# A ViT tower on one core: the hand-written instruction lists of the tokenizer's tail, layer 1 and the attention in another order

## The diff under test

The order of steps is changed in four lists; no step of the computation is added, removed or altered. Fillers are moved, merged and put into other banks. The PE list has 52 fillers after it, 51 before.

```diff
 PE
             attend(9)
-            pe.wait_ge(s("masked"), 2 * STEPS)
             tokens_major(0)
             values(1)
-            keep_warm(4, 1)
+            pe.wait_ge(s("masked"), 2 * STEPS)
+            keep_warm(4, 2)
             local_proj(1)
             turn_x(0, 0)
-            keep_warm(4, 1)
             local_major(1)
...
             states(0)
+            keep_warm(4, 1)
+            global_spread(1)
             keep_warm(4, 2)
-            global_spread(1)
-            keep_warm(4, 1)
             mix(0)
             global_proj(1)
-            keep_warm(4, 1)
             tokens_major(1)
             pe.wait_ge(s("val_ready"), KC)
-            keep_warm(3, 5)
+            keep_warm(3, 6)
             turn_x(1, 0)
-            keep_warm(3, 1)
             turn_x(0, 1)
             ternary(0)
             val_in(1)
             gate_in(1)
             states(1)
-            pe.wait_ge(s("val_ready"), KC * G)
             turn_x(2, 0)
-            keep_warm(3, 1)
+            keep_warm(3, 2)
             latent_and_v(0)
             mix(1)
             head_products(0)
-            keep_warm(7, 2)
+            pe.wait_ge(s("val_ready"), KC * G)
+            keep_warm(7, 1)
             att_mask(0)
             att_scores(0)
             turn_x(1, 1)
-            keep_warm(7, 1)
+            keep_warm(3, 1)
             ternary(1)
-            keep_warm(7, 3)
             spread_att(0, 0)
             spread_att(0, 1)
+            keep_warm(0, 2)
             spread_att(0, 2)
-            keep_warm(7, 2)
             spread_att(0, 3)
             spread_att(0, 4)
             spread_att(0, 5)
-            keep_warm(7, 1)
             turn_x(2, 1)
-            keep_warm(7, 1)
+            keep_warm(0, 2)
             latent_and_v(1)
             head_products(1)
...
             latent_out(0)
-            keep_warm(3, 1)
+            keep_warm(3, 2)
             spread_att(1, 0)
...
             spread_att(1, 5)
-            keep_warm(3, 2)
+            keep_warm(3, 1)
+            keep_warm(3, 3)
             latent_out(1)
...
             turn_gate(1)
+            keep_warm(3, 3)
             keep_warm(3, 1)
             pe.wait_ge(s("halved"), 2 * G)
...
             pe.transpose(bank[4][:, 0:E8], cut_row, ident[0:E8, 0:E8]).then_inc(s("cut_turned"), 1)
-            keep_warm(3, 2)
+            keep_warm(3, 1)
 DVE
             ternary_weight()
+            global_shift(1)
             gates_out(0)
-            global_shift(1)
             global_norm(1)
...
             weigh(0, 1)
+            weigh(0, 2)
             sum_keys(0, 1)
-            weigh(0, 2)
             norm(2, 1)
+            sum_keys(0, 2)
             weigh(0, 3)
-            sum_keys(0, 2)
             weigh(0, 4)
+            sum_keys(0, 3)
             weigh(0, 5)
             latents_out(1)
-            sum_keys(0, 3)
+            heads_out(1)
             sum_keys(0, 4)
             sum_keys(0, 5)
-            heads_out(1)
             att_shift(1)
             att_norm(1)
             weigh(1, 0)
             weigh(1, 1)
+            sum_keys(1, 1)
             weigh(1, 2)
             weigh(1, 3)
-            sum_keys(1, 1)
             sum_keys(1, 2)
+            weigh(1, 4)
             sum_keys(1, 3)
-            weigh(1, 4)
             weigh(1, 5)
 ACT
             gates(1)
+            xT_out(2, 0)
             states_out(1)
-            xT_out(2, 0)
 POOL
             bias_base(0)
+            clear_latents(0)
             rs_tokens(1, 0)
-            clear_latents(0)
             rs_and_shift(1)
...
             rs_tokens(1, 1)
+            rs_tokens(2, 1)
             clear_latents(1)
-            rs_tokens(2, 1)
             bias_h(1)
```

## The computation

```python
pe  = conv(x, conv_w, stride 14)              # 36 patches an image, in 4 windows of 9
red = pe.mean over a window
attn = softmax((LN(red) @ la_wq) @ (LN(win) @ la_wkv[k]).T)   # local: 1 query, 9 keys, 8 heads
local_out = red + (attn @ v) @ la_proj_w + la_proj_b
cls_out   = class attention over the 4 local_out of an image  # "global" steps in the kernel
h = concat([cls_tok, local_out @ mod_w + mod_b, cls_out])     # 6 tokens
x = LN(h); gate, val = sigmoid/linear(x @ W_in.T)             # layer 0
h = h + x + scan(1 - gate, gate * tanh(val @ W_s.T)) @ W_o.T
h = h + LN(h) @ ternary(weight).T
h = h + causal_attention(LN(h)) @ o_w.T                       # layer 1, 16 heads, 6 tokens
h = h + experts(LN(h))                                        # top 48 tokens of each of 8 experts
```

## The kernel as it stood

| | |
|---|---|
| runs of before | 226.77 us median of 3 (225.34 to 227.68) |
| the profiled execution | 225.71 us, its span 223.9 us |
| busy in the span | PE 211.4 us, DVE 130.1, ACT 73.1, POOL 54.5 |
| instructions | 4105 |

### One profiled run, no edit

The page is one execution under the profiler, slowest core; times in us unless marked ns, Lnnn a source line. Parts: engine busy times, 40 slices in busy tenths (PEclk is TensorE's granted clock), DMA queues, the critical chain, the costliest instruction groups (busy, mean ns, idle before and its releaser), DMA issues.

```text
span 223.9 us, 4105 instructions
## 1 busy us (share of the span) xinstructions
PE 211.4 (94%) x1504; PEld 168.1 (75%) x1504; DVE 130.1 (58%) x419; ACT 73.1 (33%) x184; POOL 54.5 (24%) x114
## 2 busy tenths in 40 slices
PE   8899999999987999999999999999898999999995
PEld 6788988988986888878866886986766854664673
DVE  2497667667566756656865756764868636131212
ACT  2114341174666554421512333022037042130210
POOL 1133653348442015102024141300053140000000
PEclk9999999999999999999999999999999999999999
DMA  6999735980000000008999999000001207792002
GB/s 183 331 367 351 263 78 153 349 342 1 3 0 0 4 0 3 0 0 291 424 413 222 330 422 416 20 0 3 0 1 49 80 18 217 280 383 60 3 0 70
DMA packets 9748, 34.32 MB, mean 153 GB/s; under 512 B 1280, under 2 KB 3840, under 8 KB 7424
## 3 DMA queue, kind: packets, MB, share of 16 engines
q1 hardware_dynamic: 9728, 34.06, 43.3%
HBM read 32.87 MB, written 0.39 MB: 149 GB/s over the span
## 4 chain that ended last, share of the span: by engine, by line
PE 79%; DVE 10%; issue 3%; ACT 2%; DMA 2%; SPq 2%; POOL 0%; DVEq 0%
PE bank L453 17%; PE bank L1044 7%; PE bank L1018 6%; PE bank L678 6%; PE bank L577 4%; PE bank L687 4%; PE bank L442 4%; PE bank L555 4%; PE bank L602 3%; DMA bench<-patches 2%; PE bank L757 2%; PE bank L465 2%; PE bank L1051 2%; PE bank L478 2%; PE bank L986 2%
## 5 line engine op out<-in xcount | busy, mean ns | idle before, releaser
L453 PE MATMUL bank<-desk,bench 118*126 118x256 f32 x190 | 43.6, 382 | 0.6 <-DMA bench<-patches 0.6
L453 PEld LDWEIGHTS bank<-desk,bench 118*126 118x126 f32 x190 | 35.2, 190 | 5.9 <-DMA bench<-patches 1.0
L442 PE MATMUL bank<-zeros 128*128 128x256 f32 x102 | 29.5, 412 | 1.1 <-POOL small L1998 1.1
L2003 POOL TENSOR_TENSOR small<-small 96x2 f32<-96x2 f32 (+3 forms) x14 | 9.5, 680 | 64.0 <-DVE small L1316 44.9
L442 PEld LDWEIGHTS bank<-zeros 128*128 128x128 f32 x102 | 18.6, 201 | 4.0 <-POOL small L1998 1.1
L1751 ACT ACTIVATE attic<-bank,cols 128x126 f32<-128x126 f32 x38 | 15.2, 451 | 13.8 <-PE bank L465 13.8
L1098 DVE TENSOR_REDUCE bench<-bench 118x70 f32<-118x630 f32 x19 | 14.7, 798 | 5.6 <-DMA bench<-patches 5.4
L1744 ACT ACTIVATE desk<-bank 126x256 f32<-126x256 f32 x19 | 7.3, 382 | 25.8 <-PE bank L453 22.5
L2011 POOL TENSOR_TENSOR small<-small 126x1 f32<-126x1 f32 x19 | 10.5, 564 | 16.1 <-DVE small L1104 11.3
L678 PE MATMUL bank<-bench,layw 128*128 128x192 f32 x72 | 13.0, 331 | 0.5 <-ACT bench L1807 0.4
L687 PE MATMUL bank<-layw,bench 128*96 128x256 f32 x48 | 11.7, 386 | 1.4 <-DVE bench L1425 1.0
(11 more groups left out here) (223 smaller groups left out, 395.8 us busy)
## 6 DMA issues: line engine op xcount, KB each, us to landing
attic<-experts SPq DMA_DIRECT2D x10, 1024.0 KB, 8.2
desk<-experts SPq DMA_DIRECT2D x6, 1024.0 KB, 17.7
bench<-patches SPq DMA_DIRECT2D x19, 315.0 KB, 4.1
desk<-tokenizer_w SPq DMA_DIRECT2D x4, 576.0 KB, 5.5
layw<-layer_w SPq DMA_DIRECT2D x1, 2184.0 KB, 11.5
attic<-bias SPq DMA_DIRECT2D x8, 256.0 KB, 12.5
cons<-constants SPq DMA_DIRECT2D x1, 1252.0 KB, 5.6
desk<-conv_w SPq DMA_DIRECT2D x5, 128.0 KB, 3.2
```

Source lines behind the costliest of these rows:

```text
L442: mm(bank[b][:, 0:C], zeros[:, 0:P], zeros[:, :], start=True, stop=True)
L453: i = mm(conv_bank[t % 2][0:TP, 0:C], xt[t % XRING][0:KP, k, :], convw[0:KP, k, :], start=(k == 0), stop=(k == KX - 1))
L2003: pool.tensor_tensor(rs, var, half[0:parts, 0:rs.shape[1]], ALU.pow).then_inc(s(name), 1)
```

## On the chip

New time over old: 0.9898, so faster.

| | before | after |
|---|---|---|
| median (lowest to highest) | 226.13 us (225.34 to 231.37), 21 runs | 223.62 us (222.93 to 226.58), 21 runs |
| profiled execution, its span | 225.71, 223.9 us | 223.71, 221.9 us |
| instructions | 4105 | 4107 |

The ratio is 0.9898, with an interval of 0.9872 to 0.9924: faster by about 1%. The profiled executions differ by 2.00 us. In both, the granted clock was at its full level (2.4 GHz) in every slice. Of the 21 runs after, 14 had a mean granted clock of 0.998 or more, and their median is 223.46; the others had 0.983 to 0.992 and are slower.

The account below looks back on a forecast made before the run. The prediction took PE to bound the kernel (79% of the chain), partly through fillers. Its terms, +0.28 - 0.23 - 1.37 - 0.43, summed to -1.75 us; against the median 226.77 it forecast 225.0, range 223.0 to 227.1.

Parts of the forecast that it names:

- Tail, +0.28: At 100 to 104 us, one more filler ahead of local_proj(1) delays local_out(1), so local_major(1) starts 0.28 us later.
- `global_spread(1)` and `mix(0)`, 0: At 110 to 118 us, exchanged fillers and swapped DVE steps lie beside the wait for DVE's scan: 0.
- POOL, -0.23: At 118 to 121 us, moving clear_latents(0) ahead of rs_tokens(1, 0) lets norm(0, 1) and turn_x(0, 1) start earlier: -0.23 us.
- The sign named for this step: On DVE, line L1325 of group 1 would start next without idle time for POOL.
- ACT, 0: At 127 to 131 us, xT_out(2, 0) moves ahead of states_out(1); the scan slips, no gain gets past mix(1): 0.
- Group 0, -1.37: Attention, 140 to 147 us: fewer fillers on PE's chain, so latent_and_v(1) starts at 145.58, not 146.95: -1.37 us.
- Group 1, together 0: Attention, 155 to 162 us: added filler costs 0.2, DVE's alternating sums and weighings give 0.2: together 0.
- Ranking, -0.43: At 167 to 176 us, one filler fewer between a transpose and the ranking product at 174.42 counts in full: -0.43 us.
- Its other bound: Ranking: gain of 0 if the rows' move by DMA becomes last in front of the gather.
- DVE in PE's place: Rival, 140 to 147 us: norm(2, 1) comes late behind weigh(0, 2); at 1.4 late 226.4 us; chance 0.17.
- More than the sum: Rival: added fillers at 101, 128, 156 and group 0's last two hide, sums fill DVE idle: -2.8, 224.0 us; chance 0.15.
- The clock: Rival: TensorE's clock falls to 1.2 GHz in group 0's attention, adding 3.35 us: 228.4 us or more; chance 0.05.

Follow-up runs that it names:

- the kernels with fewer fillers: Changed kernel less six fillers (ratio 0.9937), and changed kernel less three fillers with one added ahead of the gather's wait for the moves (ratio 0.99).
- the kernel with fewer fillers: Changed kernel less six fillers: one each ahead of local_proj(1), latent_and_v(1), spread_att(1, 0), latent_out(1), two ahead of spread_att(0, 2); 224.99 us, ratio 0.9937.
- two kernels that took fillers where PE then idled: Changed kernel without 15 fillers from turn_gate(1) to the gather: 227.83 us; without 26 from attend(9) to latent_out(1): 230.24 us.
- group 0 alone: Kernel before with four fillers at new places instead of seven between ternary(1) and latent_and_v(1): 225.86 us, ratio 0.9948.
- group 0 undone: Changed kernel with the old seven fillers back between ternary(1) and latent_and_v(1): 227.81 us, ratio 1.0023.
- the one with three more fillers ahead of that place: Kernel before with the four fillers for seven in group 0, plus three more behind turn_gate(1): 226.11 us, ratio 0.9963.
- the kernel without the 15 fillers: Changed kernel without its 15 fillers from turn_gate(1) to the gather: 227.83 us, ratio 1.0067.

## Afterwards

### Why the prediction was right, point by point

The forecast was 225.0, with a range of 223.0 to 227.1; the measured median of 223.62 lies in it, 1.4 below the forecast. The mechanism named as the largest is the one that acts: fillers on PE's chain in group 0. No step failed; three sizes were off. First, the base: the sum was set against 226.77, the median of three runs, and 21 runs give 226.13; that is 0.64 of the 1.4. Second, the sum of -1.75 measured -1.97 in the trace, 0.22; that it came so near is in part luck, since POOL gave 0.16 less than forecast and group 0, group 1 and ACT together 0.41 more. Third, the medians differ by 2.51 and not by 1.97. Of this other half microsecond the runs show a part: at full clock after has a median of 223.46, and before 225.58 to 225.82 in three sessions, so 2.1 to 2.4. The rest is the mix of executions, and whether the changed kernel keeps its clock more often (14 of 21 against 41 of 81) is not settled. The chance of 0.63 for "within 1%" went with the sum, 0.8%; the ratio is at 1.02%, and its interval lies on both sides of 1%.

- *Tail, +0.28:* +0.26. `local_out(1)` is on the chain, as said; one more filler costs, and taking it out again (the kernels with fewer fillers) gives 0.26 back.
- *`global_spread(1)` and `mix(0)`, 0:* +0.23 all along.
- *POOL, -0.23:* -0.07, the term of the sum that was mis-sized. The move of the memset does let the root start earlier, but the sum gave that root the 0.74 that it took before, and it takes 0.86, and it starts 0.07 behind its statistics (119.15 + 0.31), not 0.04; so 0.15 of the 0.23 went. The sign named for this step, `norm(0, 1)` without idle time for POOL, did not come (0.27 idle), and why the root takes longer isn't shown. The 0.07 by which the memset had lengthened `norm(1, 0)` came back, as the rows said. By the Trainium skill's page "SBUF — State Buffer", section "Who interferes with whom", where VectorE and GpSimd lock each other out of a shared port pair, it would have been 0.34; no row here shows an engine that stands still for the whole length of the other's instruction: the norm beside the memset took 0.07 more, the root 0.74 and 0.86 beside that norm.
- *ACT, 0:* -0.07 together with what stands behind it. The scan ended at 130.55, within the bounds of 130.15 to 130.77, and it is now the releaser of `mix(1)`: the cover is used up, as foreseen.
- *Group 0, -1.37:* -1.59 (alone -1.60). `latent_and_v(1)` starts at 145.59, as worked out (145.58); that the two agree to 0.01 is luck, as the sum was made from starts of the chain, where it is 145.75, and the group began 0.10 later than the sum had it. 0.08 more came up to the scores.
- *Group 1, together 0:* -0.12. The added filler costs 0.18 (0.2), DVE's alternation gives 0.30 (0.2). With the old DVE list this stretch gives 0.11.
- *Ranking, -0.43:* -0.43 at the ranking product and -0.37 at the gather, in the kernel with that edit alone -0.43 and -0.36. Its other bound, the rows' move, is real: PE waits for it ahead of the gather in six of the fourteen profiles.
- *The rivals.* DVE in PE's place did not happen, but by little: the norm ended at 144.06, and the weight load of `turn_x(2, 1)` started at 144.20. In the kernel with fewer fillers DVE did take it, not by the norm but by `weigh(0, 0)` ahead of `spread_att(0, 3)`, the step that the prediction had placed beside the two fillers. "More than the sum" happened in one of its pieces, the sums of group 1. The clock did not fall in the profiled execution of after, but 7 of its 21 executions had a mean clock of 0.983 to 0.992, and where they lose it no trace shows; two kernels that took fillers where PE then idled show that the rival's price was right in kind, with 3.8 and 4.3 us. So the same edit, a filler less, gives 0.43, nothing, or costs microseconds, by what stands at its place.

### What to carry to other kernels

A filler costs its full time where the instructions behind it wait for nobody, and nothing where another engine releases the next one; the chain and the idle times tell the two apart better than the busy share. The chain alone can mislead: two fillers on it (0.92 us at 141.41) cost nothing, because the step of DVE that released the products behind them ended no earlier than they did. So look up when the other engine's step behind a filler ends, before you count the filler. Take fillers off the chain until another engine's step ends last, and no further: one step on, DVE's weighing and ACT's copy bound the same place and little is gained. Where PE would idle, leave them, since the stretch behind may run at half the clock; and judge by many executions, as one that waits for a late transfer can hide or invent a microsecond and a half.

### What the runs showed of the hardware

*The clock falls behind idle time in some executions, and once without it.* In the kernel with group 0 alone the clock went to 0.50 while PE idled 1.71 us for a late move, and in the one with group 0 undone, where PE idled 2.15, it was at 0.50 in part of the gather; in the one with three more fillers ahead of that place PE idled 1.72 and in the one with fewer fillers 1.84, and the clock stayed at 1.00. The Trainium skill, page "TensorE: Matmul & The Clock Gate", section "HAM oscillation — how this bites in real kernels", describes products that run at the low clock after PE waited for a transfer, in a kernel whose waits were longer than these; the first two traces agree with it (2.23 us lost in the gather of the first), the two others show that a wait of such length alone isn't enough.

The kernel with group 0 undone shows another fall that no wait precedes. PE is busy through all of the first window, and the second begins ahead of every step that a kernel here changes; in before the clock was at 1.00 there. The third is the one in the gather.

```profile
90.00:97.10 7.10, 7.10 (x52) 6.13 (x50) 4.80 (x18) 2.65 (x9) 0.59 (x2) 1.00 0.00 0
97.10:100.50 3.40, 3.40 (x28) 2.47 (x31) 0.76 (x3) 1.07 (x2) 0.00 (x0) 0.50 0.00 0
...
179.00:182.40 3.40, 3.40 (x13) 3.40 (x12) 0.12 (x1) 0.13 (x1) 3.09 (x6) 0.50 0.33 89
```

So some of the spread between executions needs no change in the lists. What else decides was not found.

*A transfer with two landing times.* The slowest of the 12 moves from SBUF to SBUF (L410, two sets of six on one queue, some 0.6 us apart in a set) landed after 2.1 to 2.3 us in eight of the fourteen profiled kernels (before and after among them) and after 3.3 to 4.2 in six. In five of the six it is the sixth move, the last that PE's gather waits for; in the kernel without the 15 fillers it is one of the second set. It isn't the moment of issue: the sixth starts at 171.30 in the changed kernel, landing after 2.10, and at 171.31 in the one below, landing after 4.16.

```profile
171.31 4.16 DMA bench<-bench
...
175.52 0.70 PE bank L442 x2
```

This is before with group 0's edit and three more fillers: its gather came 1.3 us later for this wait, at full clock throughout. Why it lands late, and in how many executions, stays open.
